# Turning x by DMAs within SBUF and VectorE's 32x32 transposes in five of eight feed-forward blocks

**Profile.** The page is one execution under the profiler, slowest core; times in us unless marked ns, Lnnn a source line. Parts: engine busy times, 40 slices in busy tenths (PEclk is TensorE's granted clock), DMA queues, the critical chain, the costliest instruction groups (busy, mean ns, idle before and its releaser), DMA issues.

```text
span 487.9 us, 7734 instructions
## 1 busy us (share of the span) xinstructions
PE 469.6 (96%) x2434; PEld 296.9 (61%) x2442; DVE 312.7 (64%) x650; ACT 350.1 (72%) x652; POOL 83.8 (17%) x144
## 2 busy tenths in 40 slices
PE   6999999999999999999799899999999999999994
PEld 3666646565566566656799656656565565656652
DVE  6456668777777857669987954555545645554434
ACT  3898777888787878875656456686677676776674
POOL 4332801432052302122311101000100010000000
PEclk9999999999999999999989999999999999999998
DMA  8992431221022200000000000002000200020002
GB/s 282 356 323 79 116 117 45 64 84 42 22 77 73 59 1 0 1 1 1 1 0 2 2 0 0 1 14 74 1 1 0 86 1 0 0 87 0 2 1 91
DMA packets 22468, 25.74 MB, mean 53 GB/s; under 512 B 2464, under 2 KB 12960, under 8 KB 22432
## 3 DMA queue, kind: packets, MB, share of 16 engines
q1 hardware_dynamic: 22432, 25.30, 16.4%
HBM read 21.10 MB, written 4.19 MB: 52 GB/s over the span
## 4 chain that ended last, share of the span: by engine, by line
PE 85%; DVE 6%; ACT 5%; issue 2%; DMA 1%; SPq 0%; ACTq 0%; DVEq 0%
PE bank L485 64%; PE bank L502 12%; PE bank L418 3%; PE bank L615 2%; PE bank L397 1%; PE bank L565 1%; DMA stage<-in_L_ffn_w_up_dram 1%; ACT stage L830 1%; DVE doubled L945 1%; ACT inter L718 1%; PE bank L592 1%; DVE x_res L297 1%; PE bank L605 1%; ACT signs L720 1%; ACT t_xhi L676 1%
## 5 line engine op out<-in xcount | busy, mean ns | idle before, releaser
L954 DVE SCALAR_TENSOR_TENSOR inter<-bank,up_scale,inter 128x512 f32<-128x512 f32 (+1 forms) x86 | 64.5, 751 | 97.5 <-PE bank L485 89.9
L945 DVE SCALAR_TENSOR_TENSOR doubled<-signs,inter 128x512 int16<-128x512 int8 (+1 forms) x116 | 80.5, 694 | 52.0 <-ACT signs L720 26.3
L485 PE MATMUL bank<-t_xhi,t_wup 128*128 128x512 f32 (+1 forms) x348 | 110.7, 439 | 0.0
L485 PE MATMUL bank<-t_xhi,t_wgate 128*128 128x512 f32 (+1 forms) x348 | 97.8, 402 | 0.8 <-ACT t_xhi L676 0.8
L693 ACT ACTIVATE signs<-inter 128x512 int8<-128x512 f32 (+1 forms) x86 | 54.0, 628 | 50.8 <-DVE inter L954 50.1
L485 PE MATMUL bank<-t_xlo,t_hgate 128*128 128x512 f16 (+1 forms) x348 | 90.2, 382 | 0.0
L485 PE MATMUL bank<-t_xlo,t_hup 128*128 128x512 f16 (+1 forms) x348 | 89.4, 379 | 0.0
L699 ACT ACTIVATE ints<-doubled 128x512 int8<-128x512 int16 (+1 forms) x116 | 72.7, 627 | 15.7 <-DVE doubled L945 15.5
L485 PEld LDWEIGHTS bank<-t_xhi,t_wup 128*128 128x128 f32 (+1 forms) x348 | 64.8, 186 | 20.4
L485 PEld LDWEIGHTS bank<-t_xhi,t_wgate 128*128 128x128 f32 (+1 forms) x348 | 63.7, 186 | 16.4 <-ACT t_xhi L676 1.1
L686 ACT ACTIVATE inter<-bank,silu_scale 128x512 f32<-128x512 f32 (+1 forms) x88 | 59.9, 681 | 19.0 <-PE bank L485 16.2
(11 more groups left out here) (104 smaller groups left out, 497.1 us busy)
## 6 DMA issues: line engine op xcount, KB each, us to landing
stage<-in_L_ffn_w_gate_dram SPq DMA_DIRECT2D x20, 256.0 KB, 5.5
stage<-in_L_ffn_w_up_dram SPq DMA_DIRECT2D x20, 256.0 KB, 3.9
stage<-in_L_ffn_w_down_dram SPq DMA_DIRECT2D x20, 256.0 KB, 4.6
out_dram<-x_res SPq DMA_DIRECT2D x15, 256.0 KB, 2.0
x_res<-in_L_attn_x_dram SPq DMA_DIRECT2D x3, 1024.0 KB, 9.5
x_res<-in_L_attn_x_dram SPq DMA_DIRECT2D x4, 256.0 KB, 3.7
stage<-in_L_ffn_w_gate_dram SPq DMA_DIRECT2D x2, 192.0 KB, 5.6
stage<-in_L_ffn_w_up_dram SPq DMA_DIRECT2D x2, 192.0 KB, 4.9
```

Source lines behind the costliest of these rows:

```text
L485: last = nc.tensor.matmul(to[0:isz[i], 0, :], w[:, k, P * i:P * i + isz[i]], m.xt[part][:, k, :], start=(opens and k == 0), stop=(closes a ...
L945: nc.vector.scalar_tensor_tensor(doubled[0:n, p, :], signs[0:n, p, :], -0.5, inter[0:n, p, :], ALU.mult, ALU.add).then_inc(s.doubled, 1)
L954: nc.vector.scalar_tensor_tensor(inter[0:n, i % 2, :], bank[UP_BANK + i % 2][0:n, 0, :], up_scale[0:n, i:i + 1] if m.ternary else 2.0, int ...
```

**Timings so far.**

- time, median of 3 runs: 489.87 us (488.67 to 490.67)
- the profiled execution: 489.7 us, span in the trace 487.9 us
- TensorE matmul (PE) busy: 469.6 us, 96%
- TensorE weight load (PEld) busy: 296.9 us, 61%
- ScalarE (ACT) busy: 350.1 us, 72%
- VectorE (DVE) busy: 312.7 us, 64%
- GpSimd (POOL) busy: 83.8 us, 17%
- chain that ended last: PE 85%, DVE 6%, ACT 5%, issue 2%, DMA 1%
- of it, gate and up matmuls (L485): 64%
- of it, down matmuls (L502): 12%
- of it, x transposes (L418): 3%

**Reference program.**

```python
def _L0_ffn_ref(x, w_gate, w_up, w_down):          # w_gate, w_up: 1376 x 512, w_down: 512 x 1376
    xf = x.astype(jnp.float32) / 128.0
    gate = jnp.einsum('bsh,ih->bsi', xf, w_gate)
    up = jnp.einsum('bsh,ih->bsi', xf, w_up)
    inter = jax.nn.silu(gate) * up
    inter_q = jnp.trunc(jnp.clip(inter * 128.0, -128.0, 127.0)).astype(jnp.int8)
    down = jnp.einsum('bsi,hi->bsh', inter_q.astype(jnp.float32), w_down)
    return jnp.trunc(jnp.clip(down * 128.0, -128.0, 127.0)).astype(jnp.int8)

x = x + 0.5 * _L0_ffn_ref(_layernorm(x), w_gate, w_up, w_down)
x = x + _L0_attn_ref(_layernorm(x))
x = x + 0.5 * _L0_ffn_ref(_layernorm(x), w_gate, w_up, w_down)
```

**Modification.** The x of blocks 2, 3, 5, 6 and 7 isn't turned by TensorE any more. After `xn` is normalized (VectorE now does so in units 4 to 7 instead of 6 to 9), 16 DMAs of 64 KB each move its 32x128 pieces within SBUF to four free slots of `stage` (`x_quarters`), in rows of 512 bytes. VectorE then transposes each 32x32 square from there back into `xn` (four instructions, two after the doubling of unit 9 and two before the product of unit 10). ScalarE and VectorE make the high part and the rest from `xn` in SBUF instead of from PSUM. The order of the 512 features changes: chunk k holds every fourth feature from k, so the remaining transposes of x (blocks 0, 1 and 4) and those of the gate and up weights in block 0 read with a stride of four elements. In the changed blocks the down product begins with ten matmuls for each of the first two groups and then takes the last unit's for both. Three semaphores are merged into others.

```diff
+        x_quarters = stage[:, SLOTS - ST:SLOTS, :].rearrange("p s (a f) -> p s a f", a=4)
...
+        def flips(m, first):
+            return m.ternary and not first
...
+            def move_x(blk, count):
+
+                sp.wait_ge(s.ln_done, ST * (blk + 1))
+                for a in range(4):
+                    for c in range(4):
+                        sp.dma_start(x_quarters[32 * c:32 * c + 32, :, a, :],
+                                     xn[32 * a:32 * a + 32, :, P * c:P * c + P]).then_inc(s.x_moved, 16)
+
             if m.ternary:
                 for kind in range(3):
                     for i in range(IT):
                         load_again(kind, i)
+                        if kind and i == MOVE_AT - 1:
+                            move_x(kind + 1, kind)
...
             with sp.Fori(0, NB - 1) as j:
+                if m.ternary:
+                    move_x(NB + j + 1, 3 + j)
                 store(j)
...
                         dst, src, c = to[:, k, 0:isz[i]], weights[0:isz[i], slot, P * k:P * k + P], isz[i]
+                        if m.ternary:
+                            src = weights[0:isz[i], slot, k::KC]
...
                     for k in range(KC):
-                        last = nc.tensor.transpose(to[:, k, :], xn[:, st, P * k:P * k + P], ident[:, :])
+                        src = xn[:, st, P * k:P * k + P]
+                        if m.ternary:
+                            src = xn[:, st, k::KC]
+                        last = nc.tensor.transpose(to[:, k, :], src, ident[:, :])
...
+                if flips(m, first):
+                    for st in range(2):
+                        pe.wait_ge(s.down_copied, ST * (blk - 1) + st + 1)
+                        part(st, range(IT - 1))
+                    for st in range(2):
+                        part(st, [IT - 1]).then_inc(s.down_ready, 1)
+                    for st in range(2, ST):
+                        pe.wait_ge(s.down_copied, ST * (blk - 1) + st + 1)
+                        part(st, range(IT)).then_inc(s.down_ready, 1)
+                    return
...
-                    turn_x(blk + 1)
+                    if not flips(m, first):
+                        turn_x(blk + 1)
                     down(blk, first)
...
+            def keep_flipped_x(f, j, k):
+
+                if k == 0:
+                    act.wait_ge(s.up_ready, (NB * f + j + 1) * IT)
+                    act.wait_ge(s.x_flipped, ST * flipped_blocks(f, j))
+                nc.scalar.activation(m.xt[0][:, k, :], xn[:, k, :], ACT.Copy, scale=X_SCALE).then_inc(s.x_hi, 1)
...
+                    if flips(m, first) and i == IT - 1:
+                        keep_flipped_x(f, j, 0)
+                        sign_of_inter(blk, i)
+                        keep_flipped_x(f, j, 1)
+                        keep_ints(blk, i)
+                        if f == 0:
+                            sign_of_slot(j, i)
+                        keep_flipped_x(f, j, 2)
+                        keep_flipped_x(f, j, 3)
+                        break
...
-                at_least(dve, s.turned_x, n - ST + 1)
+                if m.ternary:
+                    at_least(dve, s.x_lo, ST * blk)
+                else:
+                    at_least(dve, s.turned_x, n - ST + 1)
...
+            def flip(f, j, st):
+
+                if st == 0:
+                    dve.wait_ge(s.x_moved, 256 * flipped_blocks(f, j))
+                nc.vector.transpose(xn[:, :, P * st:P * st + P].rearrange("p k (a t) -> p a k t", a=4),
+                                    x_quarters[:, st, :, :].rearrange("p a (r k) -> p a k r", k=KC)
+                                    ).then_inc(s.x_flipped, 1)
+
+            def keep_flipped_rest(blk, k):
+
+                dve.wait_ge(s.x_hi, ST * blk + k + 1)
+                nc.vector.scalar_tensor_tensor(m.xt[1][:, k, :], xn[:, k, :], X_SCALE,
+                                               m.xt[0][:, k, :].bitcast(F32),
+                                               ALU.mult, ALU.subtract).then_inc(s.x_lo, 1)
...
-                stats_at, apply_at = (3, 8) if first else (0, 6)
+                stats_at, apply_at = (3, 8) if first else (0, 4) if m.ternary else (0, 6)
...
+                    if flips(m, first) and not last and i == IT - 1:
+                        flip(f, j, 2)
+                        flip(f, j, 3)
...
                     double_inter(blk, i)
+                    if flips(m, first) and not last and i == IT - 2:
+                        flip(f, j, 0)
+                        flip(f, j, 1)
```

More of the change, by code:

```diff
@@ L100, in __init__ @@
             self.down_max = sem(f"{program}_down_max")
-            self.down_max_all = sem(f"{program}_down_max_all")
+            self.max_of_all = sem(f"{program}_max_of_all")
             self.down_scale = sem(f"{program}_down_scale")
             self.x_lo = sem(f"{program}_x_lo")
+            self.x_moved = sem(f"{program}_x_moved")
+            self.x_flipped = sem(f"{program}_x_flipped")
             self.sign_ready = sem(f"{program}_sign_ready")
@@ L106, in __init__ @@
             self.worst_row = sem(f"{program}_worst_row")
-            self.worst_all = sem(f"{program}_worst_all")
             self.verdict = sem(f"{program}_verdict")
@@ L143, in macaron @@
     CHECK0 = (IT + 1) // 2
+    MOVE_AT = 7
     assert H == 512 and C % P == 0 and P % B == 0 and max(CHECK0 + IT, KC + IT, 16) <= H0
@@ L249, in macaron @@
         constants = sem("constants")
-        zeros = sem("zeros")
         ident_made = sem("ident_made")
@@ L265, in at_least, with flipped_blocks, turned_blocks @@
                 eng.wait_ge(semaphore, value)
+        def flips(m, first):
+            return m.ternary and not first
+        def flipped_blocks(f, j):
+            return j + 3 * f
+        def turned_blocks(m, blk):
+            return {0: 0, 1: 1, NB: 2}[blk] if m.ternary else blk
         def part_of(st):
@@ L673, in keep_x @@
             def keep_x(blk, st, n=None):
-                act.wait_ge(s.turned_x, ST * blk + (st if n is None else n) + 1)
+                act.wait_ge(s.turned_x, ST * turned_blocks(m, blk) + (st if n is None else n) + 1)
                 nc.scalar.activation(m.xt[0][:, :, P * st:P * st + P], quarters(TURN_BANKS[st]),
                                      ACT.Copy, scale=X_SCALE if m.ternary else 1.0).then_inc(s.x_hi, 1)
+            def keep_flipped_x(f, j, k):
[3 more added lines that the diff above has]
+                nc.scalar.activation(m.xt[0][:, k, :], xn[:, k, :], ACT.Copy, scale=X_SCALE).then_inc(s.x_hi, 1)
             def silu_of_gate(blk, i):
@@ L811, in ffn_block @@
                         sign_of_slot(j, i)
-                if not last:
+                if not flips(m, first):
                     keep_x(blk + 1, 0)
                     keep_x(blk + 1, 1)
-                keep_ints(blk, IT - 1)
-                if not last:
+                    keep_ints(blk, IT - 1)
                     keep_x(blk + 1, 2)
@@ L1016, in ffn_block @@
                     if first and i == 5 and m.ternary:
-                        dve.wait_ge(s.down_max_all, 1)
+                        dve.wait_ge(s.max_of_all, 1)
                         nc.vector.tensor_scalar(down_scale[:, :], down_max[:, 1:2], 2 * ACT_SCALE, None,
@@ L1037, in ffn_block @@
                     for st in range(ST):
-                        keep_x_rest(blk + 1, st)
+                        if first:
+                            keep_x_rest(blk + 1, st)
+                        else:
+                            keep_flipped_rest(blk + 1, st)
                 def finish(st):
@@ L1267, in vector_program @@
                 nc.vector.memset(viol[:, :], 0.0).then_inc(s.checked, 1)
-                dve.wait_ge(zeros, 1)
+                dve.wait_ge(constants, 3)
                 scales(0)
@@ L1338, in pool_program @@
                 pool.wait_ge(s.down_max, 1)
-                nc.gpsimd.partition_all_reduce(down_max[:, 1:2], down_max[:, 0:1], P, RMAX).then_inc(s.down_max_all, 1)
+                nc.gpsimd.partition_all_reduce(down_max[:, 1:2], down_max[:, 0:1], P, RMAX).then_inc(s.max_of_all, 1)
                 halve_weights(range(2, 9))
@@ L1378, in pool_program @@
                 pool.wait_ge(s.worst_row, 1)
-                nc.gpsimd.partition_all_reduce(worst[:, 1:2], worst[:, 0:1], P, RMAX).then_inc(s.worst_all, 1)
-                pool.wait_ge(s.worst_all, 1)
+                nc.gpsimd.partition_all_reduce(worst[:, 1:2], worst[:, 0:1], P, RMAX).then_inc(s.max_of_all, 1)
+                pool.wait_ge(s.max_of_all, 2)
                 nc.gpsimd.tensor_copy(verdict[:, :], worst[:, 1:2]).then_inc(s.verdict, 1)
@@ L1408, in pool_constants @@
             nc.gpsimd.memset(eps[:, :], EPS).then_inc(constants, 1)
-            nc.gpsimd.memset(scale_col[:, :], 0.0).then_inc(zeros, 1)
-            pool.wait_ge(constants, 2)
+            nc.gpsimd.memset(scale_col[:, :], 0.0).then_inc(constants, 1)
+            pool.wait_ge(constants, 3)
```

**Predicted.** TensorE was taken as the bound, with at most 8.75 us to regain; 3 x 1.35 us (second pass) + 2 x 0.3 us (first pass) = 4.65 us gained, giving 485.3 us, range 481.5 to 494.

**Effect.** Slower: a run takes 7.5% more time than it did.

The change makes the kernel slower: 526.81 us (median of 4 runs, 525.29 to 527.76) against 490.27 us beside it (488.67 to 491.35), a ratio of 1.0755 with a 95% interval of 1.0725 to 1.0785. The profiled execution's span is 525.7 us against 487.9 us.

The account below looks back on a forecast made before the run.

Parts of the forecast that it names:

- what there was to gain: End of five blocks: taking the transposes of x off TensorE gives back at most 5 x 1.75 = 8.75 us.
- the last unit's way to the down matmuls: End of a second-pass block: VectorE's four transposes delay the last unit's product 1.25 us; 1.35 of 1.75 us are kept.
- 0.85 us to spare: Second pass: integers ready at 424.09, TensorE busy with 20 down matmuls until 424.94, before counting VectorE's added transposes.
- its wait of TensorE of 0.4 us: Second pass, before the last down matmuls: transposes end 1.25 us late, so TensorE waits 0.4 us.
- the DMAs just in time: Between normalizing and VectorE's transposes: DMAs have 8.2 us, need some 5 to 6, and sixteen issues add to that.
- the length of a transpose: VectorE at a block's end: about 0.65 us for each of four, estimated from other 512-element rows of 0.54 to 0.75 us.
- The way to the other side: DMAs or strided transposes take twice the time: last product 3 us later still, five blocks lose about 2 us each, 499 us.
- The strided weight transposes of block 0: Block 0: the strided weight transposes could cost something too; no size given.

**Why the prediction was wrong.**

The prediction was 485.3 us, 1% faster; the kernel took 526.8 us against 490.3, 7.5% slower, far outside the range of 481.5 to 494.

**The main cause.** In each changed block the last unit's product waits on VectorE behind the four transposes, and these wait for sixteen DMAs that are issued one after the other. So TensorE stands idle for 5.4 to 7.7 us before the last down matmuls, 30.7 us in all, and then runs the first of them at half its clock, which costs 12 us more. With one DMA of the sixteen and transposes of 32 columns instead of 512 these waits were gone and the kernel took 481.6 us, 7.7 us less than before the change.

**Right: what there was to gain.** The prediction took the sixteen transposes of x on TensorE, 1.75 us a block and 8.75 us in all, as the most that could come back, because TensorE alone is the chain there. With one DMA of the sixteen and transposes of 32 columns the kernel got 7.7 us of it.

**Right: where the danger lay.** The prediction named the last unit's way to the down matmuls as what could end last, with 0.85 us to spare, and the landing of the DMAs as the condition. That is where the time was lost. With the measured sizes the prediction's own path comes out right in the second pass: its wait of TensorE of 0.4 us, for transposes of 2.6 us, grows to 1.8 us for the 4.0 us that they took (1.77 us measured with one DMA of the sixteen), and to 5.3 us with the 3.5 us that VectorE stood for the DMAs at the end of block 6 (5.37 us measured). So on this path the sizes were wrong, not the order of the steps; the slow matmuls behind the wait were left out.

**Wrong: the DMAs just in time.** This is the step that failed most. The prediction costed the transfer: 128 packets for each DMA engine, with a fixed part 5 to 6 us, and of the issues it said only that they "add to that", with no size. The issues were most of it. Each held SyncE's queue for 0.60 us, with 0.04 us between them; sixteen take 10.3 us, and the last lands 2.05 us after its issue: 12.3 us against the 8.2 us that there were. VectorE stood 3.5 to 5.4 us in each block. With DMAs of half the size the issue took 597 ns instead of 601 and the kernel 525.6 us; with one DMA instead of sixteen, of full size, it took 494.9 us instead of 526.8.

The prediction did not read the queue's own rows in the trace of the kernel before. Here are its second loads of the up and down weights and its stores, 256 KB each but for the last load of each kind, 192 KB (ns min/median/max on SyncE's queue):

```profile
L349 SPq DMA_DIRECT2D stage<-in_L_ffn_w_up_dram x11: 327/328/328, 79.2 to 114.9; - x11
L346 SPq DMA_DIRECT2D stage<-in_L_ffn_w_down_dram x11: 367/368/383, 130.1 to 165.8; - x11
L360 SPq DMA_DIRECT2D out_dram<-x_res x12: 338/339/688, 328.0 to 435.5; - x12
```

At 0.33 to 0.37 us sixteen issues are 5.2 to 5.9 us, and with 2.0 to 2.8 us for the last to land, as stores and loads took there, an estimate is 7.2 to 8.7 us. Against 8.2 us that leaves no margin, but it is still far from the 12.3 us measured: that a DMA within SBUF holds the queue for 0.60 us stands in no row of the kernel before.

The Trainium skill ("DMA: Bandwidth & Descriptors", section "Rules for kernel authors") says that spreading DMAs over several issuing engines brings no bandwidth and only saves issue time on the sequencers. Here issue time is what binds, as the run with half-size DMAs shows; a second queue was not tried.

**Wrong: the length of a transpose.** The prediction put 0.65 us on each, from other VectorE operations on 512 elements (0.54 to 0.75 us). They took 1.04 us, four of them 4.0 us instead of 2.6. With the DMAs out of the way this alone made TensorE wait 1.8 to 2.3 us a block and the kernel take 494.9 us: it would have turned the forecast gain into a loss even with the DMAs in time (one run, against 488.4 to 490.8 us before the change).

**Missing: the clock.** The prediction priced a wait of TensorE at its own length. After the waits the granted clock was 0.50, 1.2 GHz instead of 2.4, and the 24 down matmuls behind them took 7.2 to 8.3 us instead of 5.36. With idle matmuls put into the wait, and nothing else changed, the clock stayed at 1.00, the 24 matmuls took 5.36 us and the kernel 513.8 us. The Trainium skill ("TensorE: Matmul & The Clock Gate", section "What's actually happening") puts it so: "the default state is throttled, and activity releases the throttle". The trace agrees, with 0.50 after a wait of 5.4 us and 1.00 where idle matmuls filled it.

**The way to the other side** in the prediction was the right one (DMAs or transposes at twice their time), but its price of 2 us a block and 499 us was far too low: the kernel lost 36.5 us, over 7 us a block, because both came, one after the other (the DMAs at 12.3 us, the transposes at 1.6 times the estimate), and the clock with them. The strided weight transposes of block 0, which it named without a price, cost 0.8 us.

**What to carry to other kernels.**

Cost a chain of DMAs at the queue that issues them as well as at the bytes: many small DMAs from one queue take their number times the issue time, and the trace shows that time on the queue's own rows. When work is taken off the engine that bounds the kernel, add up what now lies in series before its next instruction can start, and price the wait with the slower clock after it, not only with its length.

**What the runs showed of the hardware.**

- A DMA within SBUF of 32 partitions in rows of 512 bytes held SyncE's queue for 0.60 us at 64 KB and at 32 KB alike. A store of 256 KB held it for 0.34 us in the same kernel, and a second load of the down weights (512-byte rows, up to 256 KB) for 0.37 us. What makes the one within SBUF dearer wasn't tried.
- VectorE's transpose of float32, reading with a stride of four elements, took 192 ns for 32 columns and 1043 ns for 512, so 851/480 = 1.77 ns an element; the normalization of 512 float32 elements took 0.54 us. The Trainium skill ("Vector Engine (DVE) Microarchitecture Reference", section "3.8 The reshape front-end and per-opcode configuration") says that the transpose sustains an element per cycle per lane; if the normalization's 1.06 ns an element is taken for that rate, which no run here shows, this form did not keep it. Whether the stride or the four-byte type is the reason wasn't tried.
- Reading TensorE's transposes with a stride of four elements made their weight loads longer: 98 to 146 ns for the bf16 weights, 140 to 209 ns for float32 x.
- The clock's fall isn't a matter of the wait's length alone: of two waits of 2.31 us in the kernel with one DMA, the 24 matmuls after one took 5.36 us and after the other 7.04 us.
